# A two-layer decoder: one scan of 512 columns per state, and several small VectorE instructions moved to ScalarE, TensorE and GpSimd

## The chip, the cores and the metric

One Trainium2 chip; the program runs on all 8 of its cores. Core c computes 128 of the 512 positions of one of the two sequences; every core computes the state-space layer for all positions up to its own tile, padded in front with masked rows so that all cores do the same work. There is no exchange between the cores. The metric is the time of the slowest core in microseconds (us); less is better. On each core TensorE (PE) multiplies matrices, VectorE (DVE), ScalarE (ACT) and GpSimd (POOL) work on rows of 128 partitions, SyncE (SP) starts transfers. The engines run their own instruction queues strictly in order and meet at semaphores.

## The reference, cut to what matters

The model adds six blocks to x, each behind a layer norm: a selective state-space layer (Mamba), a cross attention with SiLU weights, a mixture of 8 experts of which 2 count, a causal linear attention, a softmax cross attention, and a mixture with one expert per token. The change lies in the first block and in the value rows of the second. In short:

```python
xz = x @ W_in.T; xc = silu(causal_conv4(xz[:, :256]) + conv_b); z = xz[:, 256:]
dt, B, C = split(xc @ W_xproj.T, [1, 16, 16])      # B and C: 16 numbers a position
delta = softplus(dt * W_dt + b_dt)                 # 256 channels
for t in positions:                                # 16 states n of each of 256 channels d
    h[d, n] = exp(-exp(A_log[d, n]) * delta[t, d]) * h[d, n] + delta[t, d] * xc[t, d] * B[t, n]
    y[t, d] = sum_n h[d, n] * C[t, n] + D[d] * xc[t, d]
out = (y * silu(z)) @ W_out.T
# second block: v = ctx @ Wv.T + bv, weighted with silu(q k / sqrt(8)) under a mask
```

## The kernel before, in words

**Layout.** Channels lie on the 128 partitions; the 256 channels are two halves (`dh` = 0, 1), the 512 positions two halves of 256 (`b` = 0, 1, constant `S`). A state n is therefore four rows of 256 columns: two channel halves in each half of the sequence. The tile `hst` holds [state, channel half, 256], so the two channel halves of one state are neighbours in memory; the same holds for the decays in a PSUM bank (`half_cols(0)`, `half_cols(1)`) and for the products in `dbu`.

**The scan loop.** Two states are a pair; there are 8 pairs (`PAIRS`) in each half of the sequence, so p runs from 0 to 15. For a pair, ScalarE writes exp(acol * delta) of a state into a PSUM bank (`decay(p, k)`, L1133), once it is free of the scan of the pair before. TensorE spreads the rows of B and C over the partitions (`spread`, from three bf16 parts that sum to an f32 value and lie in blocks of 32 rows of `parts`), VectorE multiplies du = delta * x with B into `dbu` (`enter`, L701) and runs the recurrence with `tensor_tensor_scan` (`scan(p, k)`, L715): two scans of 256 columns a state, one for each channel half, starting from 0.0 in the first half of the sequence and from the last column of `hst` in the second. ScalarE copies the spread C rows into `cbc` (L1141), GpSimd multiplies them with the states (`weigh(p)`, L489, tile `hc`), and TensorE adds the products up in a PSUM bank by an identity matmul (`gather`), on top of the skip term (`skipped`, a matmul with the diagonal matrices `skip`). VectorE's order in a pair is enter(p + 1), scan(p, 0), scan(p, 1); its order is written out by hand.

**What stands between the pairs.** VectorE: the splitting of B and C into three bf16 parts for the second half of the sequence (`less_high`, `middle_parts`, `low_parts`, L624 to L635, p = 1), the series of softplus for small steps (p = 3), the bias of the value rows of the second block (`silu_value_rows`, L671, p = 4), the logarithm term and the step sizes delta and du of the second half (`logarithms`, `step_sizes`, L652 to L665, p = 5), the gating of the first half (p = 9), its residual and the moments of the next layer norm (p = 10). ScalarE: step functions (p = 0 to 3), units of a later attention that depends on the context alone (`soft_unit`, p = 5 to 8 and 11 to 15), the variances (p = 10). GpSimd: masked rows and the split of the keys (p = 0), `low_keys` and `large_steps` (p = 3), the masked value rows (p = 8, L505), norm and query splits (p = 10, 13, 14). TensorE: skip terms, value rows (p = 3), the same later units, projection and queries of the first half. TensorE's `rows_b(p + 2)` and `rows_c(p + 1)` stand before `gather(p - 1)` in its queue, so a late `hc` of pair p - 1 holds up the B rows of pair p + 3.

## Time and profile before

| what | value |
|---|---|
| runs | 201.6, 201.72, 200.17 us; median 201.6 |
| the profiled execution | 199.41 us, with a span of 197.5 us on its slowest core, core 7 |
| spans of the cores | 194.8 to 197.5 us, granted TensorE clock 0.927 to 0.974 of full |
| TensorE busy | 162.4 us, 82% |
| VectorE busy | 141.6 us, 72% |
| ScalarE busy | 107.8 us, 55% |
| GpSimd busy | 74.2 us, 38% |

"Busy" is a share of the whole span; TensorE's includes pipelined matmuls. All rows are of core 7 unless a group says otherwise. In a row that merges several instructions (x4) the microseconds are from the start of the first to the end of the last. Consecutive instructions of one engine overlap by some 0.06 us, so the distance from start to start is a little less than the duration of one. Matmul records of f32 come as two for each matmul in the program.

### The profile page before, as it was taken

What the parts mean: (1) busy time and instruction counts of PE and PEld (TensorE: products, weight loads), DVE (VectorE), ACT (ScalarE), POOL (GpSimd) and SP (SyncE); (2) the same over time, 40 slices, a digit from 0 to 9 for tenths busy, and PEclk for the clock granted to TensorE, in tenths of its full rate; (3) what the DMA queues carried; (4) which work ended last, traced back from release to release, by engine and by line L of the source; (5) the groups of instructions that cost most, each with busy time, mean ns of one, the idle gap of its engine ahead of it and who ended that gap; (6) DMA issues with size and microseconds to landing.
All of it is one profiled execution on the core that took longest, in us unless ns stands there. A gap on an engine that the chain in (4) does not pass through costs nothing.

```text
span 197.5 us, 2779 instructions; the slowest of 8 cores (194.8 to 197.5 us)
## 1 busy us (share of the span) xinstructions
PE 162.4 (82%) x901; PEld 96.8 (49%) x901; DVE 141.6 (72%) x321; ACT 107.8 (55%) x279; POOL 74.2 (38%) x71
## 2 busy tenths in 40 slices
PE   7589474887679777999967889689989999789992
PEld 2267341333344354645432664256455797445940
DVE  5477999999999999998687238976973006346445
ACT  3149996946578629799728356404736440139200
POOL 2154045657355867565352014821352000018010
PEclk9889799699999997899969799999999999999998
DMA  5899930000000000012001200000000000000000
GB/s 91 219 348 320 326 156 3 2 0 12 17 16 14 8 0 0 3 43 62 4 0 44 67 0 0 0 3 0 2 0 0 3 0 3 0 0 0 3 0 13
DMA packets 6893, 8.81 MB, mean 45 GB/s; under 512 B 2912, under 2 KB 5728, under 8 KB 6624
## 3 DMA queue, kind: packets, MB, share of 16 engines
q1 hardware_dynamic: 6880, 8.65, 15.1%
q8 instruction: 7, 0.11, 0.2%
q14 instruction: 6, 0.05, 0.1%
HBM read 7.20 MB, written 0.07 MB: 37 GB/s over the span
## 4 chain that ended last, share of the span: by engine, by line
PE 35%; DVE 32%; issue 14%; ACT 10%; DMA 3%; POOL 3%; SPq 1%; POOLq 0%; DVEq 0%; ACTq 0%
PE ps L1367 33%; DVE hst L715 14%; ACT ps L1133 3%; DMA w_inner<-pack_inner 3%; ACT att L1266 2%; DVE dbu L701 2%; ACT hst L1254 1%; DVE relu_u L845 1%; PE ps L1375 1%; DVE att L367 1%; DVE xn L576 1%; POOL att L350 1%; DVE parts L630 1%; DVE hc L940 1%; DVE oT L873 1%
## 5 line engine op out<-in xcount | busy, mean ns | idle before, releaser
L489 POOL TENSOR_TENSOR hc<-hst,cbc 128x1024 f32<-128x1024 f32 x14 | 33.0, 2359 | 31.6 <-DVE hst L715 31.6
L1367 PE MATMUL ps<-hc,w_first 128*128 128x512 f32 x64 | 33.1, 645 | 3.9 <-POOL hc L489 3.9
L1133 ACT ACTIVATE ps<-delta,acol 128x256 f32<-128x256 f32 x64 | 27.4, 469 | 12.6 <-DVE hst L715 12.5
L412 POOL TENSOR_TENSOR rstd<-veps,mhalf 128x2 f32<-128x2 f32 x10 | 7.1, 713 | 54.7 <-DVE veps L571 54.7
L715 DVE TENSOR_TENSOR_SCAN hst<-ps,hst,dbu 128x256 f32<-128x256 f32 x32 | 21.4, 731 | 0.5 <-issue 0.4
L701 DVE TENSOR_TENSOR dbu<-du,ps 128x1024 f32<-128x1024 f32 x16 | 19.5, 1218 | 1.3
L715 DVE TENSOR_TENSOR_SCAN hst<-ps,dbu 128x256 f32<-128x256 f32 x32 | 19.8, 670 | 0.0
L1367 PE MATMUL ps<-parts,pickb 96*128 96x256 bf16 x64 | 11.5, 283 | 9.8 <-ACT cbc L1141 9.8
L1367 PEld LDWEIGHTS ps<-hc,w_first 128*128 128x128 f32 x64 | 11.6, 197 | 15.4 <-issue 8.9
L1367 PE MATMUL ps<-parts 128*128 128x512 bf16 x63 | 17.4, 414 | 1.2 <-DVE parts L584 1.2
L1367 PEld LDWEIGHTS ps<-parts,pickb 96*128 96x128 bf16 x64 | 5.6, 102 | 16.8 <-ACT cbc L1141 12.3
L367 POOL TENSOR_TENSOR att<-att,keep 128x512 f32<-128x512 f32 x6 | 8.2, 1360 | 12.2 <-ACT att L1266 12.1
L1367 PE MATMUL ps<-w_moe,xnT 128*128 128x512 f32 (+1 forms) x28 | 11.4, 518 | 0.6 <-ACT xnT L1025 0.6
L1266 ACT ACTIVATE att<-ps 128x512 f32<-128x512 f32 (+1 forms) x18 | 8.3, 527 | 4.4 <-PE ps L1367 4.4
L1367 PEld LDWEIGHTS ps<-parts 128*128 128x128 bf16 x63 | 6.4, 107 | 8.4 <-issue 3.1
L576 DVE TENSOR_SCALAR xn<-x_res,mv,rstd 128x128 f32<-128x128 f32 x16 | 6.3, 431 | 4.6 <-POOL rstd L412 4.6
L1141 ACT COPY cbc<-ps 128x512 f32<-128x512 f32 x16 | 9.2, 578 | 0.0
L367 DVE TENSOR_TENSOR att<-att,keep 128x512 f32<-128x512 f32 (+1 forms) x12 | 8.1, 708 | 0.5 <-ACT att L1266 0.5
L1025 ACT COPY xnT<-ps 128x256 f32<-128x256 f32 x8 | 3.0, 379 | 9.8 <-PE ps L1375 9.8
L1367 PE MATMUL ps<-xc_both,w_mixer 128*128 128x256 f32 (+1 forms) x16 | 5.5, 501 | 3.1 <-ACT zs L1047 2.5
L1375 PE MATMUL ps<-w_first,xn 128*128 128x128 f32 x18 | 4.2, 311 | 4.5 <-DVE xn L576 4.4
L1367 PEld LDWEIGHTS ps<-w_xatt,w_soft 128*128 128x128 f32 x32 | 5.5, 207 | 3.4 <-issue 3.2
(221 smaller groups left out, 337.1 us busy)
## 6 DMA issues: line engine op xcount, KB each, us to landing
w_soft<-pack_soft SPq DMA_DIRECT2D x1, 2060.0 KB, 17.5
w_xatt<-pack_xatt SPq DMA_DIRECT2D x1, 1041.0 KB, 11.1
q_slots<-qparts SPq DMA_DIRECT2D x16, 64.0 KB, 2.6
w_linatt<-pack_linatt SPq DMA_DIRECT2D x1, 897.0 KB, 19.1
w_moe<-pack_moe SPq DMA_DIRECT2D x1, 588.0 KB, 18.2
w_moe<-pack_moe SPq DMA_DIRECT2D x1, 580.0 KB, 19.7
w_mixer<-pack_mixer SPq DMA_DIRECT2D x1, 520.0 KB, 7.5
w_inner<-pack_inner SPq DMA_DIRECT2D x1, 512.0 KB, 6.4
```

Of the source, the lines that this page charges most:

```text
L367: ops.tensor_tensor(part, part, keep[:, i // 2, b:b + 1, :].to_broadcast([P, heads, S]), ALU.mult).then_inc(s["xm_ready%d" % (i == 1)], 1)
L412: nc.gpsimd.tensor_tensor(rstd[:, b, :], veps[:, b, :], mhalf[:, :], ALU.pow).then_inc(s["rstd_ready"], 1)
L489: nc.gpsimd.tensor_tensor(hc[:, p % 2], hst[:, 2 * i:2 * i + 2], cbc[:, p % 2].rearrange("p k (o t) -> p k o t", o=1) .to_broadcast([P, 2, ...
L576: ins = v.tensor_scalar(xn[:, b, t, :], x_res[:, b * TT + t, :], mv[:, b, t, 0:1], rstd[:, b, t:t + 1], ALU.subtract, ALU.mult)
L701: v.tensor_tensor(dbu[:, p % 2], du[:, b].rearrange("p (o a) t -> p o a t", o=1) .to_broadcast([P, 2, DH, S]), ps[:, B_BANK[p % 2], :].rea ...
L715: ins = v.tensor_tensor_scan(hst[:, n, dh, :], ps[:, DA_BANK[k], half_cols(dh)], dbu[:, p % 2, k, dh, :], first, ALU.mult, ALU.add)
L1025: a.copy(xt(b), ps[:, NORM_BANK[layer, b], 0:S]).then_inc(s["xt_ready"], 1)
L1133: ins = a.activation(ps[:, DA_BANK[k], half_cols(dh)], delta[:, b, dh, :], ACT.Exp, scale=acol[:, dh, n:n + 1])
L1141: a.copy(cbc[:, p % 2].rearrange("p k t -> p (k t)"), ps[:, C_BANK, :]).then_inc(s["c_ready"], 1)
L1266: a.activation(weights[(b * G + g) % 3][:, 2 * i:2 * i + n, :].rearrange("p j t -> p (j t)"), ps[:, SCORE_BANK[i], 0:n * S], ACT.Silu, sca ...
L1367: return nc.tensor.matmul(out, lhsT, rhs, start=start, stop=stop, **kw)
L1375: ins = nc.tensor.transpose(ps[:, NORM_BANK[layer, b], tile_cols(i)], xn[:, b, t, :], ident)
```

## The change

What it does, in the order of the code:

- **Scans.** `scan(p, k)` runs one scan of 512 columns over both channel halves. At column 256, where the second channel half begins, the decay in PSUM is 0: ScalarE's second activation now leaves that column out, and VectorE sets it to 0.0 once in both banks. In the second half of the sequence the second channel half must start from its own last value. That is done by hand: ScalarE computes the 16 edge decays (`edge_decays`, after the decays of pair 6), GpSimd multiplies them with the last column of the states (`carried`, for states 0 to 11 after the hc product of pair 5, for states 12 to 15 after that of pair 7), and VectorE adds two of them to column 0 of the second channel half in `dbu` (`add_edges`, 8 times, between the two scans of the pair before).
- **Parts of B and C.** The three parts lie in row blocks 0, 2 and 3, so that the middle and low parts of a half are one cast of 64 partitions instead of two casts of 32. Matrices and copies span 128 rows instead of 96.
- **Value rows.** The bias comes in by a matmul with one row of ones on TensorE; ScalarE copies the two banks at p = 4. VectorE's two additions go.
- **Step sizes of the second half** go from VectorE (p = 5) to GpSimd, behind the hc product of pair 4; VectorE's logarithm term moves from p = 5 to p = 4.
- **Skip matrices** go from VectorE, between the first two products, to GpSimd.

```diff
+PART_BLOCKS = (0, 2, 3)
-MIXER = dict(wx3=DH * 96, wdtx=DH * P, wdt=DH, bdt=DH, alog=DH * NS, dskip=DH, wout=DH * P, pick=32, iota=E,
+MIXER = dict(wx3=DH * P, wdtx=DH * P, wdt=DH, bdt=DH, alog=DH * NS, dskip=DH, wout=DH * P, pick=32, iota=E,
+EARLY_EDGES = 6
+        edge = sb("edge", [P, NS])
 # GpSimd
+            def step_sizes(b):
+
+                pool.wait_ge(s["log_ready"], b + 1)
+                pool.wait_ge(s["lr_ready"], b + 1)
+                nc.gpsimd.tensor_tensor(delta[:, b], delta[:, b], relu_u[:, b],
+                                        ALU.add).then_inc(s["delta_ready"], 1)
+                pool.wait_ge(s["delta_ready"], b + 1)
+                pool.wait_ge(s["xcm_ready"], b + 1)
+                nc.gpsimd.tensor_tensor(du[:, b], delta[:, b], xcm[:, b], ALU.mult).then_inc(s["du_ready"], 1)
+
+            def carried(first, pairs):
+
+                pool.wait_ge(s["edge_decays"], 1)
+                pool.wait_ge(s["h_ready"], 2 * (first + pairs))
+                n = slice(2 * first, 2 * (first + pairs))
+                nc.gpsimd.tensor_tensor(edge[:, n], edge[:, n], hst[:, n, 1, S - 1],
+                                        ALU.mult).then_inc(s["edges_ready"], 1)
+
+            pool.wait_ge(s["du_ready"], 1)
+            for dh in range(DH):
+                ins = nc.gpsimd.tensor_scalar(skip[:, dh, :], ident, m["dskip"][:, dh:dh + 1], None, ALU.mult)
+            ins.then_inc(s["skip_ready"], 1)
+
             for p in range(NB * PAIRS - 1):
                 weigh(p)
+                if p == 4:
+                    step_sizes(1)
+                if p == EARLY_EDGES - 1:
+                    carried(0, EARLY_EDGES)
+                if p == PAIRS - 1:
+                    carried(EARLY_EDGES, PAIRS - EARLY_EDGES)
 # VectorE
-                for r in (slice(32, 64), slice(64, 96)):
-                    ins = v.tensor_copy(parts[r, b, :], rest[r, b, :])
-                ins.then_inc(s["part_middle"], 1)
+                v.tensor_copy(parts[64:P, b, :], rest[64:P, b, :]).then_inc(s["part_middle"], 1)
...
-            def silu_value_rows():
-                for part in range(2):
-                    dve.wait_ge(s["xv_psum"], part + 1)
-                    ins = v.tensor_tensor(vp[:, part, :], ps[:, SILU_V_BANK[part], :], xa["bv"], ALU.add)
-                ins.then_inc(s["xv_taken"], 1)
...
             large_steps()
+            dve.wait_ge(s["part_hi"], 1)
+            dve.wait_ge(s["relu_ready"], 1)
+            v.memset(ps[:, DA_BANK[0]:DA_BANK[1] + 1, S:S + 1], 0.0)
             logarithms(0)
...
-                for dh in range(DH):
-                    first = hst[:, n, dh, S - 1:S] if b else 0.0
-                    ins = v.tensor_tensor_scan(hst[:, n, dh, :], ps[:, DA_BANK[k], half_cols(dh)],
-                                               dbu[:, p % 2, k, dh, :], first, ALU.mult, ALU.add)
-                ins.then_inc(s["h_ready"], 1)
+                if b:
+                    dve.wait_ge(s["edge_added"], i + 1)
+                first = hst[:, n, 0, S - 1:S] if b else 0.0
+                v.tensor_tensor_scan(hst[:, n].rearrange("p a t -> p (a t)"), ps[:, DA_BANK[k], :],
+                                     dbu[:, p % 2, k].rearrange("p a t -> p (a t)"), first, ALU.mult,
+                                     ALU.add).then_inc(s["h_ready"], 1)
+
+            def add_edges(p):
+
+                i = p - PAIRS
+                dve.wait_ge(s["dbu_ready"], p + 1)
+                dve.wait_ge(s["edges_ready"], 1 if i < EARLY_EDGES else 2)
+                to = dbu[:, p % 2, :, 1, 0]
+                v.tensor_tensor(to, to, edge[:, 2 * i:2 * i + 2], ALU.add).then_inc(s["edge_added"], 1)
...
             enter(0)
-            for dh in range(DH):
-                ins = v.tensor_scalar(skip[:, dh, :], ident, m["dskip"][:, dh:dh + 1], None, ALU.mult)
-            ins.then_inc(s["skip_ready"], 1)
...
                 scan(p, 0)
+                if PAIRS <= p + 1 < NB * PAIRS:
+                    add_edges(p + 1)
...
                 if p == 4:
-                    silu_value_rows()
-                if p == 5:
                     logarithms(1)
-                    step_sizes(1)
                 scan(p, 1)
 # ScalarE
+            def silu_value_rows():
+                for part in range(2):
+                    act.wait_ge(s["xv_psum"], part + 1)
+                    ins = a.copy(vp[:, part, :], ps[:, SILU_V_BANK[part], :])
+                ins.then_inc(s["xv_taken"], 1)
...
-                    ins = a.activation(ps[:, DA_BANK[k], half_cols(dh)], delta[:, b, dh, :], ACT.Exp,
+                    ins = a.activation(ps[:, DA_BANK[k], dh * S + dh:(dh + 1) * S], delta[:, b, dh, dh:S], ACT.Exp,
...
+            def edge_decays():
+
+                act.wait_ge(s["delta_ready"], NB)
+                a.activation(edge[:, :], acol[:, 1, :], ACT.Exp, scale=delta[:, 1, 1, 0:1]).then_inc(s["edge_decays"], 1)
...
                 decay(p, 1)
+                if p == EARLY_EDGES:
+                    edge_decays()
                 rows_c(p)
...
+                if p == 4:
+                    silu_value_rows()
 # TensorE
-                mm(ps[:, SILU_V_BANK[0], :], xa["ctx"][:, 0:P], xa["wv"]).then_inc(s["xv_psum"], 1)
-                mm(ps[:, SILU_V_BANK[1], :], xa["ctxr"], xa["wv"]).then_inc(s["xv_psum"], 1)
+                for part, rows in enumerate((xa["ctx"][:, 0:P], xa["ctxr"])):
+                    mm(ps[:, SILU_V_BANK[part], :], rows, xa["wv"], stop=False)
+                    mm(ps[:, SILU_V_BANK[part], :], m["causal"][0:1, :], xa["bv"][0:1, :],
+                       start=False).then_inc(s["xv_psum"], 1)
```

## Rows read from the trace of the kernel before

**Rows 1.** Waits, 22 to 96 us: who, for whom; us in total, times, longest.
```profile
POOL hc L489 <- DVE hst L715: 31.6, 14, 10.4
...
DVE yg L724 <- PE ps L1367: 1.8, 1, 1.8
```

**Rows 2.** In order of time, 56 to 76 us: start, us, engine, instruction.
```profile
56.13 1.22 DVE L701 TENSOR_TENSOR dbu<-du,ps 128x1024 f32<-128x1024 f32 x1
...
57.27 2.43 DVE L715 TENSOR_TENSOR_SCAN hst<-ps,dbu 128x256 f32<-128x256 f32 x4
...
59.80 1.22 DVE L701 TENSOR_TENSOR dbu<-du,ps 128x1024 f32<-128x1024 f32 x1
...
60.94 2.67 DVE L715 TENSOR_TENSOR_SCAN hst<-ps,hst,dbu 128x256 f32<-128x256 f32 x4
...
63.71 1.22 DVE L701 TENSOR_TENSOR dbu<-du,ps 128x1024 f32<-128x1024 f32 x1
...
66.00 1.09 POOL L505 TENSOR_TENSOR vrd<-vp,w_mixer 128x512 f32<-128x512 f32 x1
```

**Rows 3.** The chain that ended last, core 7, then core 1: start, us.
```profile
75.39 4.78 PE ps L1367 x14
...
87.17 7.60 PE ps L1367 x26
...
83.74 2.36 POOL hc L489
```

**Rows 4.** In order of time, the start of the scan loop.
```profile
23.46 1.67 ACT L1133 ACTIVATE ps<-delta,acol 128x256 f32<-128x256 f32 x4
...
24.84 2.42 DVE L715 TENSOR_TENSOR_SCAN hst<-ps,dbu 128x256 f32<-128x256 f32 x4
```

**Rows 5.** In order of time: the casts, at first and in pair 1.
```profile
16.65 0.74 DVE L630 CAST parts<-yg 32x256 bf16<-32x256 f32 x2
...
29.65 1.04 POOL L423 TENSOR_TENSOR xc_both<-xc_both,valid_tile 128x512 f32<-128x512 f32 x1
...
30.12 1.22 DVE L630 CAST parts<-yg 32x256 bf16<-32x256 f32 x2
```

**Rows 6.** Costliest groups of the page: busy us, mean ns; idle.
```profile
L715 DVE TENSOR_TENSOR_SCAN hst<-ps,dbu 128x256 f32<-128x256 f32 x32 | 19.8, 670 | 0.0
```

**Rows 7.** A VectorE group, 60 to 100 us; one in order of time.
```profile
L732 DVE TENSOR_TENSOR x_res<-ps,x_res 128x256 f32<-128x256 f32 x2 | 0.8, 411 | 0.1
...
72.68 0.25 DVE L565 BATCH_NORM_AGGREGATE mv<-stat 128x2 f32<-128x6 f32 x2
```

**Rows 8.** Chain, order of time, page: what moves or grows.
```profile
44.25 1.18 DVE vp L671 x2
...
49.73 0.69 DVE L662 TENSOR_TENSOR delta<-delta,relu_u 128x512 f32<-128x512 f32 x1
...
39.52 1.88 PE L1367 MATMUL ps<-w_xatt 128*128 128x512 f32 x4
...
L1141 ACT COPY cbc<-ps 128x512 f32<-128x512 f32 x16 | 9.2, 578 | 0.0
```

**Rows 9.** VectorE and GpSimd masking at the same time, from 121 us.
```profile
121.65 1.38 DVE L367 TENSOR_TENSOR att<-att,keep 128x256 f32<-128x256 f32 x1
...
121.05 1.70 POOL L367 TENSOR_TENSOR att<-att,keep 128x512 f32<-128x512 f32 x1 [4.36 <-ACT att L1266]
```

**Rows 10.** Core 0's TensorE in time; its window (five engines, then clock).
```profile
53.97 3.68 PE L1367 MATMUL ps<-hc,w_first 128*128 128x512 f32 x4 [0.62 <-POOL hc L489]
57.45 0.71 PE L1367 MATMUL ps<-w_xatt,w_soft 128*128 128x154 f32 x4
58.01 0.60 PE L1367 MATMUL ps<-parts,pickb 96*128 96x256 bf16 x4
58.44 1.88 PE L1367 MATMUL ps<-hc,w_first 128*128 128x512 f32 x4
...
54.00:62.00 8.00, 8.00 (x28) 4.54 (x29) 7.76 (x11) 5.82 (x15) 4.72 (x2) 0.79 0.09 15
```

More of the change, by code:

```diff
@@ L623, in less_high @@
                 dve.wait_ge(s["part_hi"], b + 1)
-                v.tensor_tensor(rest[0:96, b, :], ps[0:96, BC_BANK[b], 0:S], parts[0:96, b, :],
+                v.tensor_tensor(rest[64:P, b, :], ps[64:P, BC_BANK[b], 0:S], parts[64:P, b, :],
                                 ALU.subtract).then_inc(s["rest_ready"], 1)
@@ L628, in middle_parts @@
                 dve.wait_ge(s["rest_ready"], b + 1)
-                for r in (slice(32, 64), slice(64, 96)):
-                    ins = v.tensor_copy(parts[r, b, :], rest[r, b, :])
-                ins.then_inc(s["part_middle"], 1)
+                v.tensor_copy(parts[64:P, b, :], rest[64:P, b, :]).then_inc(s["part_middle"], 1)
             def low_parts(b):
                 dve.wait_ge(s["part_middle"], b + 1)
-                v.tensor_tensor(parts[64:96, b, :], rest[64:96, b, :], parts[64:96, b, :],
+                v.tensor_tensor(parts[96:P, b, :], rest[96:P, b, :], parts[96:P, b, :],
                                 ALU.subtract).then_inc(s["parts_ready"], 1)
@@ L657, in large_steps, with step_sizes @@
                 v.tensor_tensor(relu_u[:, 0], relu_u[:, 0], du[:, 0], ALU.add).then_inc(s["lr_ready"], 1)
-            def step_sizes(b):
-                st.settle()
-                dve.wait_ge(s["lr_ready"], b + 1)
-                v.tensor_tensor(delta[:, b], delta[:, b], relu_u[:, b], ALU.add).then_inc(s["delta_ready"], 1)
-                dve.wait_ge(s["delta_ready"], b + 1)
-                dve.wait_ge(s["xcm_ready"], b + 1)
-                v.tensor_tensor(du[:, b], delta[:, b], xcm[:, b], ALU.mult).then_inc(s["du_ready"], 1)
-            def silu_value_rows():
-                for part in range(2):
-                    dve.wait_ge(s["xv_psum"], part + 1)
-                    ins = v.tensor_tensor(vp[:, part, :], ps[:, SILU_V_BANK[part], :], xa["bv"], ALU.add)
-                ins.then_inc(s["xv_taken"], 1)
+            def step_sizes():
+                dve.wait_ge(s["log_ready"], 1)
+                dve.wait_ge(s["lr_ready"], 1)
+                v.tensor_tensor(delta[:, 0], delta[:, 0], relu_u[:, 0], ALU.add).then_inc(s["delta_ready"], 1)
+                dve.wait_ge(s["delta_ready"], 1)
+                dve.wait_ge(s["xcm_ready"], 1)
+                v.tensor_tensor(du[:, 0], delta[:, 0], xcm[:, 0], ALU.mult).then_inc(s["du_ready"], 1)
             def split_queries(b):
@@ L1051, in high_part @@
                 act.wait_ge(s["ssm_psum"], b + 1)
[L1052 removed]
+                a.copy(parts[:, b, :], ps[:, BC_BANK[b], 0:S]).then_inc(s["part_hi"], 1)
             def step_abs(b):
@@ L1934, in pack_inputs @@
     pick = np.zeros((P, 32), f)
-    for k in range(3):
+    for k in PART_BLOCKS:
         pick[32 * k:32 * k + 32] = np.eye(32, dtype=f)
     wx = i["L0_attn_W_xproj"]
+    wx_parts = np.zeros((DH * P, P), f)
+    for k in PART_BLOCKS:
+        wx_parts[:, 32 * k:32 * k + 32] = wx[1:].T
     heads = lambda a: a.transpose(1, 0, 2).reshape(D, -1)
```

18 lines of the change are left out of this document (9 added, 9 removed).

## The prediction

> **What bounds the kernel now.** I read the shares of the engines first, then the chain that ended last, then the waits of the stretch that the change touches, and last that stretch in order of time. TensorE is the busiest engine over the whole span and VectorE only second; that average hides stages. The change touches the state-space stage, some 22 to 95 us. There GpSimd waited 31.6 us for VectorE's scans, while VectorE waited 1.8 us for TensorE, at the very end [rows 1]. In order of time the loop is one VectorE queue without a gap: a pair of states in the first half of the sequence is one product (L701) and four scans, 59.80 − 56.13 = 3.67 us, in the second half 63.71 − 59.80 = 3.91 us [rows 2]. So up to pair 10 every VectorE instruction taken out counts in full, as long as no other queue comes up.
>
> After pair 10 this ends. mixed(0) and moments(1, 0) run, ScalarE's `variances` stands in its queue waiting for them, and the decays of pair 11 start behind it. From 75.39 the chain is nearly all TensorE's: 4.78 us there, 7.60 us from 87.17 to the last gating [rows 3], and most of what lies between. From 73 us on a faster VectorE saves next to nothing on this core. Everything behind 95 us is unchanged work that only slides.
>
> **The sum, part by part, up to the moments of pair 10.**
>
> Start of the loop. The two skip matrices leave VectorE's queue for GpSimd, idle at that time; one of two casts leaves, a memset of two columns enters, as small as the aggregates of [rows 7]. But ScalarE's decays start at 23.46, behind a table load that depends on none of this, and four of them take 1.67 us, so the first state's two are there at 24.3 [rows 4]. The first scan can move from 24.84 to 24.4 at best, and may not move: I take 0.3 us, ends 0 and 0.45.
>
> The splitting of B and C in pair 1. The two casts took 0.74 us at the start and 1.22 in pair 1, where GpSimd's masking of rows (29.65 to 30.69) and its key product ran beside them [rows 5]. One cast of 64 partitions is half of it, 0.6 cheaper, but it comes some 0.6 us earlier against the same GpSimd work. 0.3 us, ends 0.1 and 0.6. Copying 128 instead of 96 partitions costs nothing more: a row's time goes with the columns.
>
> The scans. No row shows a scan of 512. A VectorE sum of 256 columns took 0.411 us [rows 7] and a product of 1024 took 1.22 [rows 2], about 1.05 ns a column and 0.14 fixed; a scan of 256 takes 0.670 us [rows 6], 0.26 more than the sum, which is what a second pass over the columns costs. Start to start the scans are 2.43/4 = 0.61 us apart in the first half and 2.67/4 = 0.67 in the second, where the first value is read from memory [rows 2]. With 2.08 ns a column 256 columns cost 0.53 us, and what is saved is one fixed part: 0.61 − 0.53 = 0.07 us a state in the first half, 0.13 in the second. First half 16 × 0.07 = 1.1 us; pairs 8, 9 and 10 give 6 × 0.13 = 0.8. The bounds: nothing, and the case that a column costs 1.04 ns and the rest is fixed (a rival below). The Trainium skill, "DVE: opcode table, instruction layouts, handler registers and perf-mode slots", section 6, says the built-in scan runs at half throughput because its result is fed back, which speaks for the small gain: by it the 0.07 and 0.13 stand and rival (d) falls away. No row here shows a scan of another width.
>
> Value rows. The two bias additions (1.18 us) leave VectorE [rows 8]. ScalarE copies the banks instead, 2 × 0.58 by its row for 512 columns, in pair 4, which has no unit of the later attention: 1.67 of decays + 0.58 + 1.16 = 3.4 us, within the 3.5 of a pair. TensorE gets two more f32 matmuls of 512 columns, 1.88 us by the row of the two that are there; I take it that a depth of one row makes them no shorter. Behind them stand the gathering of pair 2 and the B rows of pair 6, ready at about 38.5 + 3.76 + 1.88 + 0.3 = 44.4 against some 44.9 needed. Cover: that half a microsecond; without it pair 6 starts late by what is missing. Saved: 1.2 us.
>
> Step sizes. Two instructions, of which the first took 0.69 us [rows 8] and the second reads and writes as much: 1.3 us start to start. GpSimd does the two, each about 1.2 us (half of an hc product's 2.36 [rows 3]; its 512-column masking took 1.04 [rows 5]), between the hc products of pairs 4 and 5. hc of pair 5 is then done 2.36 + 2.5 + 2.36 = 7.3 us after the scans of pair 4 (with a little between them) instead of 3.5 + 2.36 = 5.9. Behind it stand the edge product (about 0.3), hc of pair 6, the gathering of pair 5 on TensorE, and behind that the B rows of pair 9. These are needed three pairs and one wait later (3 × 3.52 + 0.65 = 11.2 us after the same point) and would come at 7.3 + 1.9 for the gathering + 0.7 for a unit of the later attention = 9.9 [rows 10]: hidden by 1.3 us at full clock. The exponential of the edges waits on ScalarE for the step sizes; it comes up after the decays of pair 6, later than these.
>
> Edges. Eight additions of 128 × 2, of which four (pairs 8 to 11) lie before the end of the VectorE-bound part: 4 × 0.13 (two aggregates of this size took 0.25 [rows 7]) = 0.5 us against the change.
>
> Gross: 0.3 + 0.3 + 1.1 + 0.8 + 1.2 + 1.3 − 0.5 = **4.5 us**.
>
> **The shared way into memory.** A VectorE multiply of 256 columns took 1.38 us instead of 0.41: it was issued at 121.65 and can only have got going when GpSimd's of 121.05 ended, at 122.75 [rows 9]. An edge addition reads two such operands, and GpSimd's hc product runs 2.36 us from the scans' end [rows 3]. The addition is issued 1.14 + 1.20 = 2.34 us after that point, a dead heat in the plain pairs. Where GpSimd is late it is lost: in pair 7 hc of pair 6 (late by the step sizes) ends 0.65 us after the addition is due; in pair 9 the masked value rows (66.00, directly behind hc [rows 2]) hold it up to 1.0 us or not at all, I take 0.5. The logarithm that moves to pair 4 is due just ahead of the end of hc and goes between, 0.1. Together 1.25 us. The Trainium skill, "SBUF — State Buffer", section "Who interferes with whom", has this as a rule: a VectorE instruction with two SBUF inputs and a GpSimd one that reads SBUF exclude each other for a whole instruction; the trace agrees, 1.38 us against 0.41. Without it the sum is the gross one.
>
> **Net 4.5 − 1.25 = 3.3 us.** The profiled execution took 199.4 us (span 197.5 and 1.9 around it) and would take 196.1; the median of the three runs is 201.6, 2.2 above it, and gives 201.6 − 3.3 = **198.3 us**.
>
> **Rivals.**
> (a) All of the gross sum and a bit at the end. The scans land beside the hc products, not in them, the start gives 0.45, the cast 0.6, and on the last five pairs 0.9 comes through, as on core 1, whose chain runs through hc products in part of that stretch [rows 3]. 4.5 + 0.15 + 0.3 + 0.9 = 5.9: 195.7 us. For it: the dead heat. Against: TensorE's chain on core 7 [rows 3].
> (b) The exclusion costs its full price: logarithm 1.8 (behind two GpSimd products), 0.65, 1.0 and 0.1 twice: 3.6 us, leaving 0.9: 200.7 us, no change by measurement.
> (c) Slower: TensorE's clock. On core 0, after TensorE had waited, for the last 0.62 us on GpSimd, four gathering records took 3.68 us, with the granted clock at 0.79 in this window, against 1.88 one pair later [rows 10]; the levels are 1.2 and 2.4 GHz. A pair's TensorE work, 0.71 + 0.60 + 1.88 = 3.2 us, becomes 6.3. Now the place has slack. In the changed kernel GpSimd delivers hc of pair 5 late, TensorE waits some 1.6 us, and the slack behind it is 1.3. One pair at 1.2 GHz costs 1.6 us, which still leaves 1.7 gained (199.9); each further one is 6.3 − 3.5 = 2.8 us. From three pairs in a row on, 1.6 + 2 × 2.8 = 7.2 us against 3.3, it is a loss: 201.6 + 3.9 = 205.5 us. For it: five cores of eight fall at this place today. Against: it recovers within a pair, and the wait of pair 5 that sets it off today (VectorE's step sizes) goes.
> (d) A scan has 0.34 us fixed and 1.04 ns a column: 0.27 more a state, 22 states, 5.9 us: 192.4 us, if ScalarE and TensorE followed at some 3.0 us a pair. Against: the fixed part of 0.14 that the other VectorE rows give.
>
> **How the numbers follow.** Forecast 0.42, (a) 0.25, (b) 0.15, one pair at the low clock 0.07, (c) in full 0.06, (d) 0.05. About 1%, 2 us, is what can be told from no change. Faster by over 1% means under 199.6: the forecast with 0.38 of its 0.42, (a), (d) and 0.03 of the single slow pair, 0.71. Slower, over 203.6: (c), 0.06, and 0.01 of (b), 0.07. Within: what is left of the forecast, 0.04, of (b), 0.14, and of the single pair, 0.04: 0.22. The range goes from under (a), with one of the runs before lying 1.4 us below their median, 194.8, to above (b), 201.2; it leaves out (c), most of (d) and a tail.
>
> **What would show it.** Right: 16 × 2 scans of 512 columns at about 1.20 and 1.26 us; two hc starts 3.5 us apart in the first half and about 3.75 in the second; moments of pair 10 at 69.6 instead of 72.9 after the same start; from there to the last gating still some 22 us. Wrong in the scan term if a scan takes 0.9 or 1.4 us. Wrong in the exclusion if the edge additions all last 0.1 to 0.2 us, or are 1 us long in plain pairs. Wrong in the cover if VectorE's product of pair 6 or 9 waits for TensorE, with gathers of 3.6 us before it. The forecast falls if VectorE's scans wait for ScalarE's decays anywhere in pairs 2 to 10.

## The result, and the profile after

The changed kernel takes 198.1 us, median of four runs (197.3 to 198.9), beside 201.2 (200.2 to 201.7) for the kernel before on the same chip: a ratio of 0.987, 95% interval 0.983 to 0.991. By that ratio the gain is 2.6 us (1.7 to 3.4), a little less than the 3.1 between the medians. The profiled execution took 197.3 us, with a span of 195.6 on core 7. Ratios leave out executions in a slower state, in which the cores of one die ran over 1% longer at a lower clock, and the profiles of two kernels below (edges on GpSimd, step sizes on VectorE) are of such executions.

First the whole: the page's first lines and some of its groups (busy us, mean ns of one, idle time before and what ended it).

```profile
span 195.6 us, 2792 instructions; the slowest of 8 cores (191.3 to 195.6 us)
PE 164.2 (84%) x905; PEld 97.2 (50%) x905; DVE 138.9 (71%) x290; ACT 108.3 (55%) x282; POOL 78.7 (40%) x77
...
L746 DVE TENSOR_TENSOR_SCAN hst<-ps,hst,dbu 128x512 f32<-128x512 f32 x16 | 20.2, 1275 | 1.1 <-ACT ps L1174 1.1
...
L746 DVE TENSOR_TENSOR_SCAN hst<-ps,dbu 128x512 f32<-128x512 f32 x16 | 19.1, 1212 | 0.0
```

A scan of 512 columns takes 1.212 us, with the first value read from memory 1.275; two of 256 took 1.340 [rows 6].

Then the waits of the stretch, 22 to 96 us.

```profile
POOL hc L504 <- DVE hst L746: 18.4, 11, 3.4
...
DVE hst L746 <- ACT ps L1174: 1.1, 2, 0.7
```

The 31.6 us of [rows 1] are 18.4: GpSimd works in part of the time in which it waited for scans. VectorE waits for ScalarE's decays only twice, behind pair 10.

Where the time went is read from two stretches of each core. From the first scan to mixed(0)'s residual (L732 before, L771 now) the kernel before took 46.88 to 46.91 us on every core; the changed one takes 44.32 on seven, core 7 among them, and 46.96 on core 1. From that residual to the last gating it was 22.89 to 23.09 and is 22.54 to 23.08. Behind the last gating nothing was changed. The first scan itself starts at 24.8 as a mean of the cores before and at 24.2 after, but single cores lie up to 1.8 us to either side of these means. So the gain that the trace shows is the first stretch, 2.57 us, and up to 0.35 us in the second. That 0.35 is the difference between the cores whose TensorE keeps the full clock there: 22.89 us before (cores 1 and 6) and 22.54 to 22.55 after (cores 0 and 2). The other six have a gathering of 2.6 to 3.5 us in pair 11 in both kernels, and gain nothing.

VectorE and GpSimd in time order in the changed kernel, core 7 (start, us, engine, instruction): a plain pair (one product, two states' scans and nothing else), then the edge additions of pairs 7 to 10 with what GpSimd does beside two of them.

```profile
47.14 2.33 DVE L746 TENSOR_TENSOR_SCAN hst<-ps,dbu 128x512 f32<-128x512 f32 x2
49.58 1.22 DVE L731 TENSOR_TENSOR dbu<-du,ps 128x1024 f32<-128x1024 f32 x1
...
54.32 1.22 DVE L746 TENSOR_TENSOR_SCAN hst<-ps,dbu 128x512 f32<-128x512 f32 x1
55.45 0.57 DVE L756 TENSOR_TENSOR dbu<-dbu,edge 128x2 f32<-128x2 f32 x1
55.94 1.21 DVE L746 TENSOR_TENSOR_SCAN hst<-ps,dbu 128x512 f32<-128x512 f32 x1
...
59.59 0.18 DVE L756 TENSOR_TENSOR dbu<-dbu,edge 128x2 f32<-128x2 f32 x1
...
63.39 1.07 DVE L756 TENSOR_TENSOR dbu<-dbu,edge 128x2 f32<-128x2 f32 x1
...
68.48 0.13 DVE L756 TENSOR_TENSOR dbu<-dbu,edge 128x2 f32<-128x2 f32 x1
...
53.63 2.37 POOL L504 TENSOR_TENSOR hc<-hst,cbc 128x1024 f32<-128x1024 f32 x1
...
61.03 2.37 POOL L504 TENSOR_TENSOR hc<-hst,cbc 128x1024 f32<-128x1024 f32 x1 [1.28 <-DVE hst L746]
63.35 1.10 POOL L539 TENSOR_TENSOR vrd<-vp,w_mixer 128x512 f32<-128x512 f32 x1
```

In the plain pair two states' scans take 49.58 − 47.14 = 2.44 us up to the next product, where four scans took 59.80 − 57.27 = 2.53 [rows 2]. Below it, the same addition of two columns takes 0.13 to 0.18, 0.57 or 1.07 us. The one of 55.45 ends with GpSimd's hc product, at about 56.0. The one of 63.39 is due just when an hc product ends and GpSimd's masked value rows begin (63.35), and ends with those, at 64.45.

Last core 1, the one core on which the stretch was not shortened: TensorE from 36 us on, and VectorE's product of pair 6.

```profile
36.67 1.06 PE L1417 MATMUL ps<-parts,pickb 128*128 128x256 bf16 x4
37.52 1.83 PE L1417 MATMUL ps<-w_xatt 128*128 128x512 f32 x2
39.28 1.12 PE L1417 MATMUL ps<-w_xatt,w_mixer 1*128 1x512 f32 x2
40.33 1.13 PE L1417 MATMUL ps<-w_xatt 128*128 128x512 f32 x2
41.39 1.12 PE L1417 MATMUL ps<-w_xatt,w_mixer 1*128 1x512 f32 x2
42.44 3.68 PE L1417 MATMUL ps<-hc,w_first 128*128 128x512 f32 x4
45.94 0.61 PE L1417 MATMUL ps<-parts,pickb 128*128 128x256 bf16 x4
...
46.37 1.22 DVE L731 TENSOR_TENSOR dbu<-du,ps 128x1024 f32<-128x1024 f32 x1 [3.12 <-PE ps L1417]
```

Its windows over the same time (busy us of five engines, granted clock, DMA share, GB/s):

```profile
26.00:32.00 6.00, 2.60 (x8) 0.99 (x8) 5.76 (x8) 4.22 (x11) 4.38 (x4) 1.00 0.06 20
32.00:38.00 6.00, 5.33 (x11) 2.45 (x12) 5.86 (x7) 5.24 (x13) 3.41 (x2) 0.53 0.00 1
38.00:44.00 6.00, 6.00 (x10) 1.65 (x9) 5.15 (x5) 3.37 (x8) 4.53 (x3) 0.78 0.01 1
44.00:50.00 6.00, 6.00 (x23) 3.21 (x22) 3.52 (x4) 2.19 (x7) 3.63 (x3) 0.84 0.09 16
```

The new bias matmuls are those with one row (`1*128`). Directly behind them the gathering of pair 2 runs at the lower of the two clock levels, 3.68 us instead of 1.88. The B rows stand behind it, and VectorE's product of pair 6 waits 3.12 us for them. The clock had fallen once before on this core, behind TensorE's waits of 2.26 and 0.58 us up to 33.10. It was back at 1.00 from 40 to 42 us, while the later value rows ran, and at 0.50 from 43 us on, so the gathering of 42.44 is a second fall.

In the chain of core 7, in time order, TensorE's two long links are there as before, 2 us earlier and no shorter [rows 3]:

```profile
73.39 4.79 PE ps L1417 x14
...
85.17 7.60 PE ps L1417 x26
```

### The profile page after: what moved, and what is told of

Same layout as the page of the kernel before. It is cut to its first block, busy times and chain, and to the rows that moved or that the text cites. A ratio compares the mean times of both kernels' runs of the same rounds, so it can differ in the third digit from the quotient of the medians.

```text
span 195.6 us, 2792 instructions; the slowest of 8 cores (191.3 to 195.6 us)
## 1 busy us (share of the span) xinstructions
PE 164.2 (84%) x905; PEld 97.2 (50%) x905; DVE 138.9 (71%) x290; ACT 108.3 (55%) x282; POOL 78.7 (40%) x77
## 4 chain that ended last, share of the span: by engine, by line
PE 36%; DVE 21%; issue 18%; ACT 13%; POOL 8%; DMA 2%; POOLq 0%; DVEq 0%; SPq 0%; ACTq 0%
PE ps L1417 34%; DVE hst L746 6%; POOL hc L504 3%; ACT ps L1174 3%; DMA x_res<-x 2%; ACT att L1316 2%; DVE xn L610 1%; PE ps L1425 1%; ACT hst L1304 1%; DVE relu_u L880 1%; DVE att L372 1%; POOL rstd L417 1%; POOL att L355 1%; DVE dbu L756 1%; DVE hc L975 1%
## 5 line engine op out<-in xcount | busy, mean ns | idle before, releaser
L504 POOL TENSOR_TENSOR hc<-hst,cbc 128x1024 f32<-128x1024 f32 x14 | 33.0, 2360 | 18.4 <-DVE hst L746 18.4
L746 DVE TENSOR_TENSOR_SCAN hst<-ps,hst,dbu 128x512 f32<-128x512 f32 x16 | 20.2, 1275 | 1.1 <-ACT ps L1174 1.1
L746 DVE TENSOR_TENSOR_SCAN hst<-ps,dbu 128x512 f32<-128x512 f32 x16 | 19.1, 1212 | 0.0
L1417 PE MATMUL ps<-parts,pickb 128*128 128x256 bf16 x64 | 11.0, 281 | 7.6 <-ACT cbc L1187 7.5
L1417 PEld LDWEIGHTS ps<-parts,pickb 128*128 128x128 bf16 x64 | 5.8, 102 | 14.1 <-ACT cbc L1187 9.5
L1417 PE MATMUL ps<-xc_both,w_mixer 128*128 128x256 f32 x16 | 5.5, 503 | 3.2 <-ACT zs L1082 2.5
L1298 ACT COPY gT<-ps 8x256 f32<-8x256 f32 (+1 forms) x3 | 1.0, 325 | 11.4 <-PE ps L1703 11.4
```

The lines of the kernel that those rows point to most:

```text
L504: nc.gpsimd.tensor_tensor(hc[:, p % 2], hst[:, 2 * i:2 * i + 2], cbc[:, p % 2].rearrange("p k (o t) -> p k o t", o=1) .to_broadcast([P, 2, ...
L746: v.tensor_tensor_scan(hst[:, n].rearrange("p a t -> p (a t)"), ps[:, DA_BANK[k], :], dbu[:, p % 2, k].rearrange("p a t -> p (a t)"), firs ...
L1417: return nc.tensor.matmul(out, lhsT, rhs, start=start, stop=stop, **kw)
```

## The experiments

"Stretch" is first scan to mixed(0)'s residual, "tail" from there to the last gating; both are given per core, since each is nearly the same on all cores that do not wait. Each experiment's ratio is to the kernel before, run beside it.

### One part undone at a time

**Two scans a state again, no edges.**

```
-    first = hst[:, n, 0, S - 1:S] if b else 0.0
-    tensor_tensor_scan(hst[:, n] ..., first, ...)        # 512
+    for dh in range(DH):
+        first = hst[:, n, dh, S - 1:S] if b else 0.0
+        tensor_tensor_scan(hst[:, n, dh, :], ..., first, ...)   # 256
-    add_edges(p + 1); carried(...); edge_decays(); memset(...)
```

> The changed kernel with two scans of 256 columns a state, as before, and so without edge decays, edge products, edge additions and the memset; all other parts of the change stay. Measure inside the trace: from the first scan to the residual of the first half (x_res) it is 46.9 us before and 44.3 us after. My theory: one scan of 512 saves 0.045 us a state in the first half and 0.115 in the second, 16 x 0.045 + 6 x 0.115 = 1.4 us of this stretch, and the edge additions cost 0.5 + 0.1 + 1.0 + 0.1 = 1.7 us of it, so this kernel needs 44.0 us, as fast as the changed one or 0.3 us faster. Rival, the scan is what makes the kernel faster: 45.7 us or more, 1.4 us slower or more.

Measured: 199.4 us, 0.991 (0.986 to 0.995). Stretch 43.95 on core 2 and 44.29 to 44.31 on five; cores 0 and 7, with waits of 1.17 and 2.57 us for TensorE at pair 6, 45.37 and 46.75. The 0.35 us between 43.95 and 44.30 is in one row of core 1, VectorE's logarithm in pair 4, where a plain one takes 0.67:

```profile
43.43 1.02 DVE L680 SCALAR_TENSOR_TENSOR delta<-expu,lnu 128x512 f32<-128x512 f32 x1
```

It is shut out as the edge additions were: it comes up just behind the start of GpSimd's k parts (43.40, 0.50 us) and gets going when they end. So without the long scan and its edges the stretch is as short as with them, or shorter. The fused scan, the part named first in the change, gives nothing here: over the stretch it saves about 1.4 us and its edges cost 1.7 (the table below).

**The edges on GpSimd.** The addition for pair p + 2 stands in GpSimd's queue directly behind the hc product of pair p, and ahead of the masked value rows.

```
-  VectorE, between the two scans of pair p:  add_edges(p + 1)
+  GpSimd, behind hc of pair p:               add_edges(p + 2)
```

> The changed kernel with the eight edge additions done by GpSimd, right behind its hc product of two pairs before and ahead of the masked value rows. My theory: VectorE loses 0.5 + 0.1 + 1.0 + 0.1 us of instructions and of waiting for GpSimd's memory access up to the residual, so the stretch from the first scan to the residual takes 42.6 us instead of 44.3; the stretch from there to the last gating stays at 23.0 us and the kernel is 1.7 us faster. Rival 1, GpSimd is the next bound: hc products start later, TensorE's gathering and B rows too, and less than 0.8 us remains. Rival 2, the tail from the residual on is bound by VectorE as well: it shrinks by 4 x 0.13 = 0.5 us.

Measured: 196.3 us, 0.980 (0.970 to 0.990). Stretch 42.59 to 42.64 on seven cores, 44.27 on core 4 (a wait of 1.80 us for TensorE at pair 6); tail 22.37 to 22.39, 23.08 on core 4. The same additions, on GpSimd, core 4:

```profile
58.48 0.20 POOL L523 TENSOR_TENSOR dbu<-dbu,edge 128x2 f32<-128x2 f32 x1
...
62.17 0.20 POOL L523 TENSOR_TENSOR dbu<-dbu,edge 128x2 f32<-128x2 f32 x1
62.31 1.10 POOL L549 TENSOR_TENSOR vrd<-vp,w_mixer 128x512 f32<-128x512 f32 x1
```

All 1.7 us that the edges cost VectorE in the stretch come back, since on GpSimd, which has the time, the addition is never shut out by GpSimd's own products. The tail was expected to stay at 23.0 us and is 22.4 on seven cores. Two things differ there: VectorE's four additions are gone, and the gathering of pair 11 keeps the full clock on seven cores, where it did on two. Beside those two cores (22.54) the tail is 0.16 us shorter.

**Step sizes and logarithm back on VectorE, in pair 5.**

```
+  VectorE, pair 5:  logarithms(1); step_sizes(1)
-  VectorE, pair 4:  logarithms(1)
-  GpSimd,  pair 4:  step_sizes(1)
```

> The changed kernel with the step sizes of the second half on VectorE in pair 5 again, and the logarithm term with them. My theory: 1.34 us more on VectorE, less the 0.36 us that the first edge addition waits for a late hc product: 45.3 us from the first scan to the residual instead of 44.3, 1.0 us slower. Rival, moving them to GpSimd only moved the wait (B rows of pair 9 late): 44.3 us, no difference.

Measured: 200.3 us, 0.996 (0.992 to 1.000). Stretch 45.66 to 45.94, core 0 47.60. The sum behind the expected 45.3 holds in its parts: 1.3 us more for the two instructions, and the addition in pair 7 is down to 0.14. But on the two cores without a wait (4 and 7) the logarithm is shut out by GpSimd's hc product (first row, core 4: 1.03 us), which makes 45.66 and 45.68. On five cores the product of pair 6 waits 0.71 to 0.76 us for TensorE, since pair 4 is shorter without the logarithm and the B rows come no sooner, which gives 45.9 (the logarithm then takes its plain 0.67, and 0.1 us is left of 45.3 + 0.75 that I can't place). VectorE in time order, one row of core 4 and two of core 0:

```profile
47.15 1.03 DVE L682 SCALAR_TENSOR_TENSOR delta<-expu,lnu 128x512 f32<-128x512 f32 x1
...
43.45 2.33 DVE L744 TENSOR_TENSOR_SCAN hst<-ps,dbu 128x512 f32<-128x512 f32 x2
48.17 1.22 DVE L729 TENSOR_TENSOR dbu<-du,ps 128x1024 f32<-128x1024 f32 x1 [2.39 <-PE ps L1416]
```

**The value rows' bias back on VectorE.**

```
-  TensorE: mm(rows, wv, stop=False); mm(one row of ones, bv row, start=False)
+  TensorE: mm(rows, wv)
-  ScalarE, pair 4: silu_value_rows()          # two copies
+  VectorE, pair 4: silu_value_rows()          # two additions
```

> The changed kernel with the bias of the value rows on VectorE in pair 4 again and without the two one-row matmuls on TensorE. My theory: 1.18 us more on VectorE, 45.5 us from the first scan to the residual on all cores instead of 44.3, 1.2 us slower. Against it stands that one core of the changed kernel had its TensorE at 0.53 to 0.84 of the clock around these matmuls and VectorE's product of pair 6 waited 3.1 us there. Rival: such a core sets the time in most runs; then this kernel is as fast as the changed one or faster, by up to 1.4 us.

Measured: 198.7 us, 0.989 (0.979 to 1.000). Stretch 45.61 to 45.66 on five cores and 45.86 to 45.87 on three, no wait of VectorE for TensorE on any. That is more than the 45.5 expected, since the logarithm behind the two additions comes up while a GpSimd instruction with two operands in memory runs (43.20 to 44.47 on core 1), and is shut out on all eight cores. Core 1:

```profile
43.92 1.10 DVE L684 SCALAR_TENSOR_TENSOR delta<-expu,lnu 128x512 f32<-128x512 f32 x1
```

That costs 0.43 us beyond the plain 0.67. About 0.3 comes back in pair 7, where the addition of the edges now takes 0.14. On the three slower cores VectorE waits 0.30 us for ScalarE's decays in pair 7. So moving the bias is worth 1.3 to 1.55 us on a core that does not wait, of which the two additions themselves are 1.2. Whether it also brings the wait to core 1 one run of eight cores can't say; that is counted below.

### The wait at pair 6

**Idle matmuls in pair 2**, on top of the edges on GpSimd: 16 bf16 matmuls of 256 columns, where TensorE waits 2.25 us for ScalarE's C rows. Nobody reads what they write.

```
+  TensorE, pair 2, ahead of rows_c(3):
+      for _ in range(16): mm(unused bank, parts[:, 0, 0:P], parts[:, 0, :])
```

> The kernel with the edge additions on GpSimd, and in pair 2, where TensorE waits 2.2 us for ScalarE's C rows, 16 bf16 matmuls of 256 columns whose result nobody reads. My theory: this wait is what the granted clock falls after (0.58 of full in the window 34 to 38 us, and on one core of eight still 0.64 at 42 to 46 us); where it stays down through the value rows, VectorE's product of pair 6 waits 1.8 to 3.1 us for B rows, and such a core sets the time of the kernel. With the matmuls no core waits there: 42.6 us from the first scan to the residual on all eight, and the kernel 1.0 to 2.0 us faster than without them (196.3 us in that session). Rival: the fall has another cause, or falls later; the same share of cores waits, no difference.

Measured: 195.6 us, 0.970 (0.965 to 0.974). Stretch 42.59 on four cores, 43.14 to 43.18 on the other four. TensorE on core 0, in time order:

```profile
35.99 1.98 PE L1418 MATMUL ps<-hc,w_first 128*128 128x512 f32 x4 [0.62 <-POOL hc L504]
...
38.80 1.02 PE L1418 MATMUL ps<-w_xatt 128*128 128x512 f32 x2
39.75 1.12 PE L1418 MATMUL ps<-w_xatt,w_mixer 1*128 1x512 f32 x2
40.80 1.13 PE L1418 MATMUL ps<-w_xatt 128*128 128x512 f32 x2
41.86 1.12 PE L1418 MATMUL ps<-w_xatt,w_mixer 1*128 1x512 f32 x2
42.91 3.44 PE L1418 MATMUL ps<-hc,w_first 128*128 128x512 f32 x4
```

The gathering ahead of the value rows now takes 1.98 us on all cores. The one behind them still falls to the low clock, on four cores. It was expected that no core would wait, and that missed: the idle time ahead was not the only cause of the low clock behind. The waits are 0.66 to 0.70 us, beside 1.17 to 3.12 in the kernels before this one (0.71 to 0.76 on five cores of one of them), since the gathering ahead no longer loses its 1.4 to 1.8 us.

**The bias by a matmul of full depth**, on top of the next section's edit: the identity times the bias on 128 rows.

```
-  mm(bank, m["causal"][0:1, :], xa["bv"][0:1, :], start=False)
+  mm(bank, ident, xa["bv"], start=False)
```

> Edge additions on GpSimd, later variances, and the bias of the value rows by a matmul of full depth (the identity times the bias row held on all 128 partitions) instead of one of a single row; no idle matmuls. Before the change no core's clock fell behind the value rows, with the one-row matmuls 1 to 3 of 8 do, though TensorE has no gap there. My theory: a matmul of one row does not count as work for the clock; with full depth no gathering behind the value rows takes 3.6 us, no core waits 1.8 us at the product of pair 6, and the kernel is 0.5 to 1.0 us faster than with one row. Rival: it is the length of the queue or the fall in pair 2 that counts; 1 to 3 cores of 8 still wait 1.8 us.

Measured: 194.2 us, 0.969 (0.962 to 0.977). Stretch 42.57 to 42.60 on seven cores. Core 4 has 43.00, with a wait of 0.53 us at pair 6: its gathering ahead takes 3.78 us and its value rows start at the low clock, but the gathering behind them takes 1.88. TensorE on core 0:

```profile
34.20 3.40 PE L1418 MATMUL ps<-hc,w_first 128*128 128x512 f32 x4 [0.62 <-POOL hc L504]
...
38.15 1.02 PE L1418 MATMUL ps<-w_xatt 128*128 128x512 f32 x2
39.01 1.02 PE L1418 MATMUL ps<-w_xatt,w_first 128*128 128x512 f32 x2
39.87 1.02 PE L1418 MATMUL ps<-w_xatt 128*128 128x512 f32 x2
40.73 1.02 PE L1418 MATMUL ps<-w_xatt,w_first 128*128 128x512 f32 x2
41.59 1.88 PE L1418 MATMUL ps<-hc,w_first 128*128 128x512 f32 x4
```

This is the reverse of the run before it. The gathering ahead of the value rows is at the low clock (on seven of the eight cores) and the one behind is not. Also, the two-record groups start 0.86 us apart instead of 1.05, so the full depth is also the faster form, by 4.11 − 3.44 = 0.67 us from the first value-row matmul to the gathering (38.80 to 42.91 above, 38.15 to 41.59 here). It is not the one-row matmul alone that is slower: the full-depth one between two of them (40.80 above) takes as long, 1.06 us to the next start. By these rows the time seems to go with the change from one depth to the other; no run has one-row matmuls alone.

**Both**, and without the identity for comparison.

> Edge additions on GpSimd, the 16 idle matmuls of pair 2 and the later variances, all together; the bias still by one-row matmuls. My theory: the parts add up, 42.6 us from the first scan to the residual on most cores, 43.2 on those where the clock falls behind the value rows (0.7 us wait), 22.1 us from there to the last gating on all: about 0.5 us faster than with the later variances alone (195.0 us in its session), by fewer slow cores. Rival: the idle matmuls only move the fall, no difference to it.

> Edge additions on GpSimd, later variances, idle matmuls in pair 2, and the bias by a matmul of full depth. My theory: 42.6 and 22.1 us on all eight cores, no wait at the product of pair 6, the least spread between the cores and about 194 us. Rival: the full-depth matmul leaves the fall as it is, then it equals the kernel with the one-row bias.

Measured: with the one-row bias (the first) 195.1 us, stretch 42.59 and on two cores 43.14 and 43.19; with all three edits 195.1 us, 0.970 (0.964 to 0.977), stretch 42.57 to 42.60 and tail 22.07 to 22.09 on all eight cores, no wait left. As a whole it cannot be told from the 194.2 us of the run without idle matmuls.

A count of the cores over all profiled executions holds the question together. The gathering directly behind the value rows took 3.4 us or more

- on 16 of 72 cores where one-row matmuls stand ahead of it (nine kernels; 1, 2, 1, 1, 4, 3, 1, 1 and 2 of 8; 14 of 56 without the two profiles named at the start),
- on 0 of 32 where none does (before, the bias on VectorE, and the two kernels with the identity).

Two pairs of kernels differ in nothing but the depth of the bias matmul: 3 of 8 cores against 0 with the later variances (next section), and 2 of 8 against 0 with the idle matmuls besides. Nor is it the level ahead: without one-row matmuls the gathering ahead of the value rows was wholly or partly at the low clock on six of eight cores before the change and on seven with the identity, and still never the one behind. Nor is it the number of matmuls, as the identity has as many. With one profiled execution a kernel, this shows that the one-row form goes with the fall. What in it makes the clock fall is not shown, and neither is why only some cores fall.

### The tail

**Variances later**, on top of the edges on GpSimd: ScalarE's square roots behind the decays and C rows of pair 11.

```
-  ScalarE, pair 10, ahead of the decays of pair 11:  variances()
+  ScalarE, pair 11, behind decays and C rows:        variances()
```

> The kernel with the edge additions on GpSimd, and ScalarE's variances taken after the decays and the C rows of pair 11 instead of ahead of them. My theory: the stretch from the residual to the last gating (22.4 us where the clock is full, 23.1 where it fell) is set by ScalarE standing 3.8 us in front of the variances: C rows of pair 11, and with them TensorE's gathering, start 2 us late and a part of them at half clock. Without it VectorE's scans bound the stretch again: 2.3 us to the first scan of pair 11, 4 pairs of 3.65, two scans, the last product and one gathering, some 21.6 us, 0.8 less. Rival, TensorE's work alone fills the stretch: 22.4 us or more.

Measured: 195.0 us, 0.966 (0.961 to 0.971). Tail 22.07 to 22.10 on all cores, from 22.38 on most of them; three cores wait 1.79 us at pair 6 (stretch 44.27 and 44.28). The gain in the tail is 0.3 us on every core that had 22.38, where 0.8 was expected. VectorE waits 0.8 us for ScalarE's decays before its last scans on all eight cores, as it did on seven without the edit. What holds back the rest is not shown.

**A spare product of pair 13.** VectorE does it twice, the second time into a buffer that nobody reads.

```
+  VectorE, ahead of enter(13):  tensor_tensor(spare, du, b_rows, mult)
```

> The changed kernel with VectorE's product of pair 13 (1.22 us) computed a second time into a tile that nobody reads, so 1.14 us more on VectorE behind the residual of the first half. My theory: from there on TensorE and ScalarE set the time, VectorE waits 0.4 and 0.7 us for the decays of pairs 14 and 15, so most of the 1.14 us is hidden: 23.1 us from the residual to the last gating stay within 0.3 us. Rival, VectorE bounds that stretch too: 24.1 us.

Measured: 199.3 us, 0.988 (0.983 to 0.993). Tail 23.67 on all eight cores. In the changed kernel it is 22.54 on the two cores at full clock and 23.0 to 23.1 on the others, so a product that takes 1.14 us from start to start costs 1.1 us on the former and 0.6 to 0.7 on the latter. My theory gave at most 0.3. Core 0 shows two parts: VectorE's last two products, with the spare product (and GpSimd's instruction beside them), then in the changed kernel.

```profile
89.62 1.78 DVE L812 TENSOR_TENSOR hc<-hst,cbc 128x512 f32<-128x512 f32 x2
89.58 0.67 POOL L475 TENSOR_TENSOR qparts<-absu,qparts 128x256 bf16<-128x256 f32 x1
...
88.88 1.41 DVE L805 TENSOR_TENSOR hc<-hst,cbc 128x512 f32<-128x512 f32 x2
```

From the residual to these products it is 20.42 us instead of 19.67, so 0.75 us comes through VectorE's queue; the rest, 0.4, is hidden, since the 0.45 us that VectorE waited for the decays of pair 15 is gone. The products themselves then take 0.37 us longer, because they are due 0.04 us after the start of a GpSimd instruction that shuts them out. Beside the six other cores the two parts are 0.53 to 0.65 and 0.49 us, and over 0.4 us of them is hidden in VectorE's last wait for TensorE, which had run at the lower clock there. So TensorE fills the chain of this stretch [rows 3], and still VectorE has less than 0.5 us of slack in it; a third of the 1.1 us is a collision and not queue time.

**The masked value rows behind the loop.** One instruction of GpSimd is moved from pair 9 to the loop's end.

```
-  GpSimd, pair 9, behind hc of pair 8:    vrd0 <- vp * strips
+  GpSimd, behind the loop's last hc:      vrd0 <- vp * strips
```

> The changed kernel (edge additions on VectorE) with GpSimd's masked value rows moved from behind the hc product of pair 8 to behind the loop. My theory: the edge addition of pair 10 lasted 1.07 us only because the masked rows held the memory access; it now lasts 0.13 to 0.2, and the stretch from the first scan to the residual is 43.4 us instead of 44.3, 0.9 us faster. Rival, the addition waits for something else (its semaphores, the gathering): still 44.3 us.

Measured: 197.2 us, 0.978 (0.972 to 0.984). Stretch 43.36 to 43.40 on seven cores (44.72 on core 7, which waits 1.79 us for TensorE at pair 6): the exclusion at pair 9 was worth 0.95 us. But the tail is 23.19 to 23.62, where it was 22.54 to 23.08, and core 2 shows why.

```profile
87.88 2.31 DVE L803 TENSOR_TENSOR hc<-hst,cbc 128x512 f32<-128x512 f32 x2
88.09 1.55 POOL L544 TENSOR_TENSOR vrd<-vp,w_mixer 128x512 f32<-128x512 f32 x1
```

The same two hc products of VectorE in the changed kernel:

```profile
86.74 1.40 DVE L805 TENSOR_TENSOR hc<-hst,cbc 128x512 f32<-128x512 f32 x2
```

The instruction collides with two other VectorE ones there, for 0.9 us. What two engines cannot do at once was moved, not removed.

## Why the prediction was right, and where its steps were not

198.3 us was forecast and 198.1 measured, with 3.3 us of gain against 3.1 between the medians and 2.6 by the ratio. The stretch up to mixed(0), which was to carry all of it but the start, gave 2.57 us where the sum has 2.95. The queue of VectorE as the bound, and the parts that it gains and loses, came out as foreseen. That the totals meet within 0.2 us is in part luck: the stretch gave less, and the end of the loop, counted at nothing, gave up to 0.35.

"Measured" is from the start of one pair's first product to that of the next pair, core 7, after against before; in pairs 7 to 10 what the edges cost is the difference with the scans' gain taken out.

| term | forecast | measured | from |
|---|---|---|---|
| cast | 0.3 | 0.26 | pair 1: 0.35 less a plain pair's 0.09 |
| scans, first half | 1.1 | 0.72 | 0.09 in each plain pair, 8 pairs |
| scans, pairs 8 to 10 | 0.8 | 0.66 | 6 × 0.11 |
| value rows and step sizes | 2.5 | 2.6 | pairs 4 and 5: 0.65 + 2.15 less 0.18 |
| edges and exclusion | −1.65 | −1.70 | 0.49 + 0.12 + 1.02 + 0.07 |
| logarithm | −0.1 | 0 | 0.67 us, as elsewhere |

- **The scan term was too large.** The mechanism is right, a pass over the columns at half the pace of a sum: (1.212 − 0.670)/256 = 2.12 ns a column. The sum had 2.08 and took the rest of the 0.61 us between starts as fixed. By the plain pair above, two states save 0.09 and not 0.14. In the second half, in the kernel with the edges on GpSimd, a pair is 3.70 us where it was 3.91 [rows 2], so 0.105 to 0.11 a state and not 0.13. This is the term that was mis-sized, by 0.5 us in all. The Trainium skill, "DVE: opcode table, instruction layouts, handler registers and perf-mode slots", section 6 (half throughput for the fed-back scan): the trace agrees, 2.12 ns a column against the 1.05 of plain operations.
- **The exclusion came out at its sum, 1.25 us, by errors of both signs.** Pair 7 cost 0.36 beyond the plain 0.13 instead of 0.65, and pair 9 0.89 instead of 0.5. For pair 9 I had taken the middle between 1.0 and nothing; the addition is due in the very moment between two GpSimd operations, and the second, which starts 0.04 us before it, goes ahead. The Trainium skill, "SBUF — State Buffer", section "Who interferes with whom" (exclusion for a whole instruction): the trace agrees, 1.07 us against 0.13 for the same two columns. The logarithm was not held up; in the changed kernel GpSimd's k parts were, 0.99 us instead of 0.51. There the logarithm starts at 44.06 and the k parts at 44.08. In the kernels with two scans again, with the step sizes on VectorE and with the bias on VectorE it is the logarithm that waits, 1.02, 1.03 and 1.10. In each of these the one that starts first by the rows went first.
- **The start was not settled.** First scans 0.6 us earlier as a mean of eight, with single cores from 2.1 us earlier to 1.4 later and core 7 0.56 us later, say neither 0 nor 0.45.
- **"From 73 us on a faster VectorE saves next to nothing" holds for core 7 and fails as a rule.** Core 7's tail is 23.08 both times. The full-clock cores gained 0.35, and with the spare product 0.75 of 1.14 us came through VectorE's queue there, with 0.37 of exclusion on top. Rival (a), which let 0.9 through, was nearer in its mechanism than in its size. Its condition, additions that land beside the hc products, did not hold.
- **The cover of half a microsecond at pair 6 was the weakest step.** It was right on seven cores and gone on core 1 (3.12 us waited), and it is gone on one to six cores in each kernel tried with one-row matmuls. It rested on 3.76 us for the four matmuls of the value rows and on the gathering behind them at full clock. The first is 4.1 us on TensorE, and the second is 3.4 to 3.7 wherever the clock falls. Core 1 is not the slowest core, so the median hardly shows it; it took 2.64 us more on that core than on the others.
- **Rival (c) had about the right price and the wrong place.** It had 1.6 us for one pair at the low clock. Core 1 lost 2.64 us, and four cores of the kernels with the edges on GpSimd 1.65 to 1.7. It put the fall between 54 and 62 us, where GpSimd delivers late. There the granted clock is now 1.00 on all eight cores, while five stood near 0.8 before. The fall that cost time came some 11 us earlier, at 42.4 us on core 1.
- **Rivals (b) and (d)** fall by the rows above, 1.25 us of exclusion and scans of 1.2 us.
- **The 1.3 us of cover at pair 9 held**: no VectorE wait for TensorE stands between pairs 6 and 10 in the changed kernel.

Six forecasts of the experiments missed by a mechanism, not by scatter: the step sizes back on VectorE (45.3 expected, 45.7 to 45.9 measured: a logarithm shut out, or the cover of the value rows gone with pair 4's length), the bias back on VectorE (45.5 against 45.6 to 45.9: a logarithm shut out), the tail with the edges on GpSimd (23.0 against 22.4), the idle matmuls (four cores still waited), the later variances (0.3 us of 0.8) and the spare product. The masked rows behind the loop gave their 0.95 us in the stretch, but lost 0.55 to 0.65 of them in the tail, which had no forecast.

## What to carry to other kernels

Two short instructions fused into one save one fixed cost, here 0.045 to 0.11 us a state, and a two-column addition that the fusion needs in the bound engine's queue can eat all of it. Put such a helper into the queue of the engine whose long instructions would shut it out, which brought 1.7 us here. Where a matmul adds a bias between matmuls of full depth, its depth of one row was no saving here; if what stands behind it is due soon, try full depth, and look at every core and not only at the slowest. When an instruction is moved, look for what it will then stand beside: in three of the six misses above an instruction collides with one of GpSimd at its new time.

## What the runs showed of the hardware that was not expected

- Where one-row f32 matmuls of 512 columns alternate with matmuls of 128 rows, groups of two records start 1.05 us apart, the full-depth ones too; where all have 128 rows, 0.86.
- Behind such matmuls TensorE's clock stood at its lower level on 16 of 72 cores, behind full-depth ones or none on 0 of 32, whatever its level had been ahead of them.
- Of two engines that exclude each other over memory the one that is due between two instructions of the other may still lose: 1.07 us for the addition at pair 9, but 0.67, nothing lost, for the logarithm at pair 4, and 1.02 to 1.10 for the same logarithm in three other kernels. In these rows the one that started first went first, by as little as 0.02 us, too little for a sum of durations to foresee.
- Two engines can bound a stretch together: with a TensorE that is at work nearly throughout, 1.14 us more on VectorE still cost 0.75 us through its queue, and 0.37 us by a collision with GpSimd at its end.
